# Two transformer layers on one core: step 6's norm roots on GpSimd, an earlier silu, and the second router's scratch in PSUM

### Which function is being tuned?

```python
x = L0_attn_x                                   # (2, 512, 256)
x = x + attention_rope(layernorm(x))            # 16 heads of 16
x = x + mixture(layernorm(x))                   # shared expert + 4 of 16 routed
x = x + attention_causal(layernorm(x))
x = x + gated_ffn(layernorm(x))                 # 704 hidden

layernorm(x) = (x - mean(x)) / sqrt(var(x) + 1e-5)
# router: s = sigmoid(x @ gate.T); b = s + bias; score of a group = sum of its 2 best b;
# the 2 best groups stay; of them the 4 best b; weight = 2.5 * s / sum of the 4 s
# expert: (silu(x @ g.T) * (x @ u.T)) @ d.T
```

### Which lines change?

Step 6's norm (second norm of a layer, first batch): its statistics begin at slot 12 of step 5, DVE makes an integer estimate of the reciprocal root, POOL takes three Newton steps and the shift, and ACT normalises with them at slots 7 to 10 (first layer) or 9 to 12 (second). The other four roots stay on ACT. Silu waits for the gate product alone, and DVE waits for the up product. The weight splits of units 2 and 36 move into step 7; the last group's output copy goes behind the first silu; the output turn and the second context turn go into units 1 and 2. The second router's scratch lies in PSUM banks 6 and 7, with some operations in other forms. The splits of the second layer's attention weights move from units 7 to 12 to units 16 to 19, 23 and 24.

```diff
-FIRST_UNIT_AT = ((4, 7, 10, 12), (4, 8, 10, 13))
+FIRST_UNIT_AT = ((4, 7, 10, 15), (4, 8, 12, 15))
+WEIGHTS_IN = (16, 17, 18, 19, 23, 24)
+ROOTS = ((0, 0), (0, 1), (1, 1), (2, 0), (2, 1), (3, 1))
+NEWTONS = ((1, 0), (3, 0))
+NORM_AT = (7, 9)
...
+        low, high = Carve(CHAIN[0], 0), Carve(CHAIN[1], TPB * EXPERTS)
+        SECOND = {"R": {n: high.take(TPB, EXPERTS) for n in ("e", "s", "b", "gm", "w")},
+                  "RG": {n: low.take(TPB, NGRP, w) for n, w in (("hi", 2), ("lo", 2), ("a", 1), ("s", 1))},
+                  "RKG": low.take(TPB, NGRP), "CG": low.take(2, TPB, NGRP, NGRP), "WSUM": low.take(TPB)}
+        ROUTE = (FIRST, SECOND)
...
@@ TensorE
-                    if c == 6 and u == 10:
+                    if c == 6 and u == NORM_AT[layer] + 4:
                         norm_to_features(2 * layer + 1, 0, 0)
-                    if c == 6 and u == 12:
+                    if c == 6 and u == NORM_AT[layer] + 5:
                         norm_to_features(2 * layer + 1, 0, 1)
...
-                if k == 2 * CH - 1:
-                    mm.then_inc(gu_ready, 1)
+                if k % CH == CH - 1:
+                    mm.then_inc((gate_ready, gu_ready)[k // CH], 1)
...
                 for k in range(2 * CH):
+                    if k == CH and n in (2, FFN_FROM + 2):
+                        second_batch_chain(n // FFN_FROM, 1, None)
                     gate_up_part(n, k)
+                if n in (1, FFN_FROM + 1):
+                    second_batch_chain(n // FFN_FROM, 0, None)
@@ VectorE
+            def estimate(half):
+                tiles = slice(TPB * half, TPB * (half + 1))
+                var, y = VE[:, tiles].bitcast(I32), GUESS[:, tiles].bitcast(I32)
+                step(dve.tensor_scalar(y, var, 1, None, ALU.logical_shift_right))
+                dve.tensor_scalar(y, y, -1.0, float(0x5f3759df), ALU.mult, ALU.add).then_inc(estimated, 1)
...
-                    if c == 6 and u < 4:
+                    if c == 5 and u in (12, 13) or c == 6 and u < 2:
...
-                    if c == 6 and u == 4:
+                    if c == 6 and u == 2:
                         variances(0)
-                        root(2 * layer + 1, 0)
+                        dve.wait_ge(var_ready, 4 * layer + 3)
+                        estimate(0)
...
-                step(dve.tensor_scalar(R["s"][:, :, :], R["e"][:, :, :], 1.0, None, ALU.add))
-                step(dve.reciprocal(R["e"][:, :, :], R["s"][:, :, :]))
+                step(dve.tensor_scalar(r["s"], r["e"], 1.0, None, ALU.add))
+                step(dve.reciprocal(r["e"], r["s"]))
...
-                own.done(dve.tensor_tensor(fl["hi"][:, :, :], b4[:, :, :, 0], b4[:, :, :, 1], ALU.max))
-                step(dve.tensor_tensor(fl["lo"][:, :, :], b4[:, :, :, 0], b4[:, :, :, 1], ALU.min))
+                own.done(dve.tensor_reduce(fl["hi"], b4, AX.X, ALU.max))
+                step(dve.tensor_reduce(fl["lo"], b4, AX.X, ALU.min))
...
             def hidden(n):
                 dve.wait_ge(silu_done, n + 1)
+                dve.wait_ge(gu_ready, n + 1)
@@ ScalarE
+                    if c == 7 and u == 8:
+                        split_expert(FFN_FROM * layer + 2)
+                    if c == 6 and 0 <= u - NORM_AT[layer] < TPB:
+                        normalise(2 * layer + 1, u - NORM_AT[layer])
-                    if c == 6 and u == 4:
-                        root(2 * layer + 1, 0)
...
             def router_exponentials(half):
                 act.wait_ge(logits_ready, half + 1)
-                if half:
-                    act.wait_ge(routed, 1)
...
             def silu(n):
-                act.wait_ge(gu_ready, n + 1)
+                act.wait_ge(gate_ready, n + 1)
                 need(act, h_done, n - 1)
+                if n in (0, FFN_FROM):
+                    act.wait_ge(pv_done, 4 * GROUPS * (n // FFN_FROM + 1) - 1)
...
             def unit(n):
+                if n in (2, FFN_FROM + 2):
+                    context_hi(n // FFN_FROM, 1, 1)
                 silu(n)
-                if n + 2 < UNITS:
+                if n in (0, FFN_FROM):
+                    take_output(GROUPS * (n // FFN_FROM + 1) - 1)
+                if n + 2 < UNITS and n not in (0, FFN_FROM):
                     split_expert(n + 2)
                 hidden_hi(n)
...
-                if 7 <= n < 13:
-                    split_weights(n - 4)
+                if n in WEIGHTS_IN:
+                    split_weights(3 + WEIGHTS_IN.index(n))
@@ GpSimd
+            def root(l, half):
+                tiles = slice(TPB * half, TPB * (half + 1))
+                var, y, f = VE[:, tiles], GUESS[:, tiles], NEWTON[:, tiles]
+                pool.wait_ge(estimated, NEWTONS.index((l, half)) + 1)
+                step(pool.tensor_scalar(var, var, -0.5, None, ALU.mult))
+                for k in range(3):
+                    step(pool.tensor_tensor(f, y, y, ALU.mult))
+                    step(pool.tensor_tensor(f, f, var, ALU.mult))
+                    step(pool.tensor_scalar(f, f, 1.5, None, ALU.add))
+                    step(pool.tensor_tensor(RSTD[:, tiles] if k == 2 else y, f, y, ALU.mult))
+                step(pool.tensor_tensor(f, MV[:, tiles, 0], RSTD[:, tiles], ALU.mult))
+                pool.tensor_scalar(SHIFT[:, tiles], f, -1.0, None, ALU.mult).then_inc(newton_done, 1)
...
                     if c == 6:
-                        normalise(2 * layer + 1, 0)
+                        root(2 * layer + 1, 0)
```

More of the change, by code:

```diff
@@ L12 @@
 from contextlib import ExitStack
+import math
 import numpy as np
@@ L48 @@
 F32R = mybir.dt.float32r
+I32 = mybir.dt.int32
 ACT = mybir.ActivationFunctionType
@@ L150, in two_layers @@
         SHIFT = sb("shift", [P, TILES])
+        GUESS = sb("root_guess", [P, TILES])
+        NEWTON = sb("newton", [P, TILES])
         stage_w = [sb(f"stage_w{s}", [P, WCOLS]) for s in range(2)]
@@ L170, in two_layers @@
         TOP = sb("top_eight", [P, TPB, 8])
-        RG = {n: sb(f"rgrp_{n}", [P, TPB, NGRP, w]) for n, w in (("hi", 2), ("lo", 2), ("t1", 1), ("a", 1), ("b", 1), ("s", 1))}
+        RG = {n: sb(f"rgrp_{n}", [P, TPB, NGRP, w]) for n, w in (("hi", 2), ("lo", 2), ("a", 1), ("s", 1))}
+        KEPT = {n: sb(f"group_{n}", [P, TPB * NGRP]) for n in ("t1", "b", "s")}
+        TIED = sb("tied", [P, TPB, NGRP, NGRP])
+        RANKED = sb("ranked", [P, TPB, NGRP])
         RKG = sb("rank_g", [P, TPB, NGRP])
@@ L177, in two_layers, with __init__, take @@
         PS = ctx.enter_context(nc.psum_tensor("psum", [P, 8, 512], F32))
+        class Carve:
+            def __init__(self, bank, first):
+                self.bank, self.at = bank, first
+            def take(self, *shape):
+                size = math.prod(shape)
+                flat = PS[:, self.bank, self.at:self.at + size]
+                self.at += size
+                if len(shape) == 1:
+                    return flat
+                names = "abcd"[:len(shape)]
+                sizes = {n: s for n, s in zip(names, shape)}
+                return flat.rearrange(f"p ({' '.join(names)}) -> p {' '.join(names)}", **sizes)
+        low, high = Carve(CHAIN[0], 0), Carve(CHAIN[1], TPB * EXPERTS)
+        FIRST = {"R": {n: v[:, :, :] for n, v in R.items()}, "RG": {n: v[:, :, :, :] for n, v in RG.items()},
+                 "RKG": RKG[:, :, :], "CG": CG[:, :, :, :, :], "WSUM": WSUM[:, :]}
+        SECOND = {"R": {n: high.take(TPB, EXPERTS) for n in ("e", "s", "b", "gm", "w")},
+                  "RG": {n: low.take(TPB, NGRP, w) for n, w in (("hi", 2), ("lo", 2), ("a", 1), ("s", 1))},
+                  "RKG": low.take(TPB, NGRP), "CG": low.take(2, TPB, NGRP, NGRP), "WSUM": low.take(TPB)}
+        ROUTE = (FIRST, SECOND)
         x_in = [sem(f"x_in{half}") for half in range(2)]
@@ L346, in norm_to_features @@
             def norm_to_features(l, half, c):
[L347 to L352, removed]
+                if (l, half, c) == (2, 0, 0):
+                    pe.wait_ge(routed, BATCH)
+                for names, s in ((DVE_NORMS, normed), (POOL_NORMS, normed_pool), (ACT_NORMS, normed_act)):
+                    if (l, half) in names:
+                        pe.wait_ge(s, names.index((l, half)) + 1)
                 to_features(half, c, norm_bank(l, half, c))
@@ L678, in _ @@
                     down(n - 2)
-                second_batch_chain(0, n, 6)
+                if n > 1:
+                    second_batch_chain(0, n, 6)
                 if n == 8:
@@ L698, in _ @@
                     down_sum(n - 2)
-                second_batch_chain(1, n - FFN_FROM, 4)
+                if n > FFN_FROM + 1:
+                    second_batch_chain(1, n - FFN_FROM, 4)
             for n in range(UNITS - 2, UNITS):
@@ L728, in root @@
                 tiles = slice(TPB * half, TPB * (half + 1))
-                dve.wait_ge(std_ready, 2 * l + half + 1)
+                dve.wait_ge(std_ready, ROOTS.index((l, half)) + 1)
                 dve.reciprocal(RSTD[:, tiles], SD[:, tiles]).then_inc(rstd_ready, 1)
@@ L734, in shift @@
```

(121 more changed lines are left out.)

23 lines of the change are left out of this document (7 added, 16 removed).

### What did one profiled run look like?

How to read it: one execution, slowest core, us unless ns; L and a number is a source line. 1 busy time by engine, 2 the same in 40 slices (tenths; PEclk the granted TensorE clock), 3 DMA queues, 4 the chain that set the end, 5 groups by cost and what they waited for, 6 DMA issues and landing times.

```text
span 553.6 us, 9508 instructions
## 1 busy us (share of the span) xinstructions
PE 515.5 (93%) x3272; PEld 389.6 (70%) x3272; DVE 359.5 (65%) x957; ACT 336.1 (61%) x613; POOL 273.4 (49%) x291
## 2 busy tenths in 40 slices
PE   7889999999989899997999999889999997989995
PEld 6866665666644488876888988776667675558885
DVE  4697677767685557579766555877777776425242
ACT  4137678767687647564466454357778767665641
POOL 8175443432422066876768577443443223336673
PEclk9979999999999999999999999979999999899999
DMA  8200000000101022322223222100000000002212
GB/s 271 106 2 0 2 11 1 1 1 1 41 18 30 0 86 72 100 67 77 86 85 87 87 87 85 59 0 2 1 2 2 1 2 1 2 1 86 86 58 76
DMA packets 10414, 24.69 MB, mean 45 GB/s; under 512 B 1664, under 2 KB 3200, under 8 KB 10368
## 3 DMA queue, kind: packets, MB, share of 16 engines
q1 hardware_dynamic: 10368, 24.10, 14.1%
HBM read 23.04 MB, written 1.05 MB: 44 GB/s over the span
## 4 chain that ended last, share of the span: by engine, by line
PE 75%; DVE 11%; ACT 7%; issue 4%; POOL 2%; DMA 0%; DVEq 0%; ACTq 0%
PE psum L336 13%; PE psum L338 12%; PE psum L337 12%; PE psum L468 10%; PE psum L491 9%; PE psum L478 8%; PE psum L403 5%; DVE maxes L807 2%; PE psum L342 2%; ACT probsT L1160 2%; PE psum L644 2%; DVE masked_scores L813 1%; DVE resid L1022 1%; PE psum L455 1%; ACT L1160 1%
## 5 line engine op out<-in xcount | busy, mean ns | idle before, releaser
L1160 ACT ACTIVATE probsT<-psum 128x512 f32<-128x512 f32 (+3 forms) x256 | 128.8, 520 | 70.1 <-PE psum L478 68.3
L1343 POOL TENSOR_TENSOR we_lo<-stage_w,we_hi 128x768 fp32r<-128x768 f32 x46 | 85.1, 1849 | 81.8 <-ACT we_hi L1226 81.6
L468 PE MATMUL psum<-kT,qT 128*128 128x512 f32 (+3 forms) x256 | 108.1, 427 | 11.9 <-DVE maxes L813 5.2
L807 DVE TENSOR_REDUCE maxes<-psum 128x1 f32<-128x512 f32 x128 | 86.0, 685 | 32.1 <-PE psum L468 30.9
L478 PE MATMUL psum<-qT,kT 128*128 128x512 f32 (+3 forms) x256 | 95.4, 383 | 3.4 <-ACT probsT L1160 2.6
L468 PEld LDWEIGHTS psum<-kT,qT 128*128 128x128 f32 x256 | 49.8, 195 | 49.0 <-DVE maxes L807 23.6
L813 DVE CUSTOM_DVE_ANT_0 masked_scores<-psum,causal_mask 128x128 f32<-128x128 f32 (+3 forms) x128 | 60.9, 487 | 27.2 <-PE psum L468 26.6
L336 PE MATMUL psum<-xT_hi,we_hi 128*128 128x512 f32 x184 | 74.5, 405 | 0.5 <-POOL we_lo L1343 0.5
L337 PE MATMUL psum<-xT_lo,we_hi 128*128 128x512 f32 x184 | 73.2, 398 | 0.0
L338 PE MATMUL psum<-xT_hi,we_lo 128*128 128x512 f32 x184 | 73.0, 397 | 0.0
L478 PEld LDWEIGHTS psum<-qT,kT 128*128 128x128 f32 x256 | 49.1, 193 | 24.7 <-ACT probsT L1160 10.9
(11 more groups left out here) (144 smaller groups left out, 1038.5 us busy)
## 6 DMA issues: line engine op xcount, KB each, us to landing
stage_w<-in_stream_w SPq DMA_DIRECT2D x46, 384.0 KB, 3.0
stage_qkv<-in_wqkv SPq DMA_DIRECT2D x2, 768.0 KB, 6.7
resid<-in_x SPq DMA_DIRECT2D x2, 512.0 KB, 5.3
out<-resid SPq DMA_DIRECT2D x8, 128.0 KB, 2.0
b_qkv<-in_bqkv SPq DMA_DIRECT2D x2, 384.0 KB, 5.5
stage_wo<-in_wo SPq DMA_DIRECT2D x2, 256.0 KB, 6.6
b_o<-in_bo SPq DMA_DIRECT2D x2, 128.0 KB, 5.3
rope_tables<-in_rope SPq DMA_DIRECT2D x1, 256.0 KB, 7.8
```

The source lines that it names most:

```text
L468: mm = pe.matmul(PS[:, BANK_S1[u % 2], 0:keys], QT[g % 2][:, h // 2, qt * P:(qt + 1) * P], KT[g % 2][:, h, 0:keys], start=True, stop=True)
L807: dve.tensor_reduce(MX[g % 2][:, h, qt:qt + 1], PS[:, BANK_S1[u % 2], 0:keys], AX.X, ALU.max).then_inc(s1_reduced, 1)
L1160: act.activation(PT[:, u % NRING, q0:SEQ], PS[:, BANK_S2[u % 2], q0:SEQ], ACT.Exp, scale=SCALE).then_inc(exp_done, 1)
L1343: pool.tensor_tensor(WE[n % WRING][1][:, :], stage_w[n % 2][:, :], WE[n % WRING][0][:, :].bitcast(F32), ALU.subtract).then_inc(we_lo, 1)
```

### How fast was the old version?

| | before |
|---|---|
| median of 3 runs | 552.49 us (552.39 to 553.34) |
| profiled execution, own time | 555.33 us |
| its span | 553.6 us, 9508 instructions |
| mean granted clock of TensorE | 0.973 |
| PE busy | 515.5 us (93%) |
| DVE busy | 359.5 us (65%) |
| ACT busy | 336.1 us (61%) |
| POOL busy | 273.4 us (49%) |
| chain that ended last, by engine | PE 75%, DVE 11%, ACT 7%, issue 4%, POOL 2% |

### Faster or slower?

The kernel now needs 2.2% less time.

| | before | after |
|---|---|---|
| median (4 runs each) | 552.71 us | 540.55 us (539.64 to 540.95) |
| ratio | | 0.9776, 95% interval 0.9759 to 0.9793 |
| profiled execution, own time | 555.33 us | 540.91 us |
| its span | 553.6 us | 538.9 us |

The kernel is 12.2 us faster by the medians. The two spans differ by 14.7 us: the profiled execution of before was 2.6 us over its median, that of after 0.4 us. Differences read from the two traces are therefore too large by some 2.5 us in all.

The account below looks back on a forecast made before the run. TensorE, busy 93% of the span, was taken to bound the kernel, with gains only where PE idles or runs at a lower clock. The terms summed to 9 us of 552.5; the forecast was 544.0 us, between 539.5 and 549.0.

Parts of the forecast that it names:

- step 6: Norm without its Sqrt and Exp table loads, while PE waits for exponentials: 3 us in the second layer, 1 us in the first.
- the earlier silu: End of first attention: silu on the gate alone, with the output copy behind it, lets PE go on, 1.5 us.
- the steady units gain nothing from the earlier silu, since PE is full there: Steady feed-forward units: no gain from silu waiting for the gate product alone, because PE is already full.
- The second router: From 240 to 260, DVE's small operations last long while POOL works; scratch in PSUM and later weight splits gain 2 us.
- The starts of the feed-forwards: First: silu on the gate alone and later output copy, 1.5 us; second: unit 36's weight split moved into step 7, 1.5 us.
- The strongest way to the other side: Fifteen Newton operations on POOL outlast the replaced normalisation; both feed-forwards start late, some 3 us each: 556 us; slower overall 0.06.

### Why was the prediction right in the whole, and where a step missed?

The forecast was 544.0 us with a range of 539.5 to 549.0; 540.55 us was measured. The direction and the range held. The sum of its parts was 9 us, which from 552.5 makes 543.5, half a microsecond under the forecast; 12.2 us were gained. That the whole came out so close is in part luck: step 6 was put 1.7 us too high and the earlier silu some 3 us too low.

**The main cause of the 12.2 us** is the chain of silu, product and residual sums through ACT and DVE in the feed-forward units. Silu begins on the gate product, and the second router weighs less on DVE. With router scratch, weight splits and silu put back together the kernel took 548.38 us, 0.9908 of before in place of 0.9776: 7.3 us. The new step 6 is worth 2.3 us and the new order at the start of each feed-forward 1.5 us, each by undoing it alone. That makes 11.1 us if the parts simply add, of 12.4 by the ratio. By the intervals of the ratios the first two are clear of noise (1.8 us each), the third only just (1.4 us).

**The step that failed** is "the steady units gain nothing from the earlier silu, since PE is full there", by which silu was put at nothing in the units. The only gain it was given, together with the order of the output copy, was 1.5 us at the start of the first feed-forward, and there it gave none: from step 7 to unit 0's down product the kernel takes 18.93 us with silu late and 18.94 us with it early. The steady units did gain nothing, 4.22 us with silu early or late. But putting the silu's wait for the up product back alone cost 3.3 us (544.33 us; 4.1 us by the traces, from the first output copy on), and 5.8 us where the second router's scratch and the weight splits were also put back. The unit in which ACT loads the Silu table behind a norm's root lost 1.3 us of this. Units in which ACT changes tables or DVE carries a norm or a router are not steady, and the last unit has no PE work to hide behind: from unit 43's first down product to the end the kernel takes 10.3 us with the late silu and 9.7 us with the early one. A step that asks "is PE full here on average?" misses the places where it waits.

**The second router**, its scratch in PSUM and the weight splits moved out of its way, was put at 2 us. In the traces units 9 to 12 shrank from 21.66 to 16.85 us, 4.8 us. The term was taken from PE's idle time in one 20 us stretch and then rounded down, while three units at 5.6 to 6.0 us beside steady ones at 4.2 us were there to be read. The mechanism was right: a comparison of 64 values took 1.81 us while POOL split weights, and takes 0.23 us with an operand in PSUM. But it was counted as one cause with two helpers, and the helpers turned out to stand in for each other: scratch back in SBUF alone gave 541.02 us, weight splits back alone 539.70 us, both together 542.80 us. What of these units the other forms of the router's operations gave, at most some 0.6 us in the traces (21.66 less 21.03, with silu late and both parts put back), was not tried.

**Step 6**, the norm without the two table loads, was put at 3 us in the second layer and 1 us in the first. With the old norm put back the kernel took 542.75 us, 2.3 us more, and its trace lost 1.9 and 0.6 us there. The mechanism was right, the clock included: it fell to 0.66 in one stretch with the two table loads and stays at 1.00 without. The sizes were too large, most likely because the profiled execution (555.33 us, mean granted clock 0.973) had a deeper fall of the clock than most executions of the same kernel (those with 0.980 or more took 552.47 to 553.32 us), and because the new norm has a wait of its own: PE stands 1.53 us in the first layer for the last normalisation, which ACT does after a weight split of 0.82 us.

**The starts of the feed-forwards** were put at 1.5 us each, the first by the earlier silu and the output copy behind it, the second by a weight split that moved into step 7. The traces have 2.33 and 1.64 us less from step 7 to the first down product. Putting the order of output copy and turns back cost 1.5 us for both together: two waits of 0.8 us for the copy. By the traces of that run these are 0.8 us at the first start and 1.0 us at the second, which leaves 0.7 us at the second for the moved weight split, under half of its 1.5 us, if the parts add. The rest of these two stages (the clock of 0.75 at the first, the moved weight splits, the last gate and up piece in slot 15) was not taken apart.

**The strongest way to the other side**, Newton steps that last longer than the normalisation, did not come about: the fifteen operations took 4.3 us, where POOL's four normalisations had taken 4.8 us. In the second layer ACT waited 0.38 us for the last of them.

### What carries over to other kernels?

An engine that is full in the steady units can still gain from a chain that starts earlier: look at the units in which another engine has an extra job, and at the last one. When two edits relieve the same queue, undoing either alone proves nothing; undo both. Price a stage by the length of its units against a steady one, not by idle time in a slice that cuts across it, and check a profiled execution's own time before pricing a clock that fell in it.

### What did the runs show of the hardware?

In these traces small DVE operations on SBUF waited for the end of a POOL operation on SBUF: operations of 16 to 64 values, which otherwise take some 0.2 us, took 1.7 to 1.9 us where POOL's split took 1.8 to 1.9 us, and ended with it to within 0.1 us. Which ones waited had not been expected. With the second router's scratch put back into SBUF, operations with two inputs in SBUF (1.75 us), and one with a single SBUF input and constants that writes to SBUF (1.72 us) waited; a reduction of one SBUF input did not (0.21 us at a moment when POOL worked), nor, in the changed kernel, operations with one of two inputs in PSUM (0.23 us). The Trainium skill, page "SBUF — State Buffer", section "SBUF: two separate sides", has DVE and GpSimd share one pair of ports under an exclusive lock that DVE takes for two SBUF inputs or in a two-port mode; the traces agree for two SBUF inputs (1.75 us against 0.23 us with one of them in PSUM); in which mode the operation of 1.72 us ran is not shown.

Two such waits of over 1 us are left in the changed kernel. One is new, and the account of the change had no place for it: unit 2's weight split now lies in step 7, beside the first batch's router, and an addition of 64 values that took 0.22 us before takes 1.92 us there. On DVE's timeline (first) and POOL's:

```profile
184.03 1.92 DVE L1019 TENSOR_TENSOR cmp_g<-cmp_g,tied 128x64 f32<-128x64 f32 x1
...
184.02 1.84 POOL L1422 TENSOR_TENSOR we_lo<-stage_w,we_hi 128x768 fp32r<-128x768 f32 x1 [14.82 <-ACT we_hi L1305]
```

The chain that ended last does not run through that operation. The other wait lies ahead of the second layer's last norm, and was there before (1.76 us):

```profile
496.17 1.77 DVE L789 SCALAR_TENSOR_TENSOR shift<-mean_var,rstd 128x4 f32<-128x4 f32 x1
...
496.07 1.85 POOL L1422 TENSOR_TENSOR we_lo<-stage_w,we_hi 128x768 fp32r<-128x768 f32 x1 [5.36 <-ACT we_hi L1305]
```

Four values per partition take 1.77 us there, and the chain that ended last runs through that operation.
